# Six chained attentions: the first feed-forward layer of attentions 1 and 5, and q, k, v of attentions 2 and 4, as three float32r products

### What is the reference?

```python
# per attention: x [16,256,256], 16 heads of 16
q, k, v = x @ Wq.T, src @ Wk.T, src @ Wv.T
attn = softmax(q @ k.T / sqrt(16))
x = layernorm(x + (attn @ v) @ Wo.T)
# after attention 1
x = layernorm(x + tanh(x @ w1.T + b1) @ w2.T + b2)
# after attention 5
x = x + relu(layernorm(x) @ w1.T + b1) @ w2.T + b2
```

### Which lines change?

`weights` and the transposed inputs get a second view at the same addresses, typed float32r. Before its attention, VectorE splits the weights concerned: it copies them rounded to float32r (upper part) and writes source minus upper part in place (lower part); this takes 4 steps for the first layer in attentions 1 and 5, and 3 steps for q, k, v in attentions 2 and 4. For each unit ScalarE writes the transposed input rounded from the PSUM bank, and VectorE writes bank minus rounded part (new events "xtl" and "xfl"; in attention 5 ScalarE applies scale and bias twice, into a plain and a rounded buffer, and VectorE subtracts these). TensorE accumulates upper x upper, upper x lower and lower x upper in the same bank. A bank stays held until the lower part has been read, except in attention 5. Places in `PRE` and `POST` move by up to some units of a head pair.

```diff
+SPLIT_X = (2, 4)
+SPLIT_H = (1, 5)
...
-    2: [("xtr", 0, -15), ("pq", 0, -13.5), ("pql", 0, -9.8), ("pk", 0, -9.8), ("q0b", 0, -9.05),
+    2: [("xtr", 0, -15), ("xtl", 0, -14.4), ("pq", 0, -13.5), ("pql", 0, -12.8), ("pk", 0, -9.8),
...
-        ("lnB", 0, 20.5), ("xff", 0, 21.2), ("ff1", 0, 22.7), ("pb", 0, 22.95), ("ff1", 1, 23.5),
+        ("lnB", 0, 20.5), ("xff", 0, 21.4), ("xfl", 0, 21.8), ("pb", 0, 21.85), ("ff1", 0, 22.7),
...
+WSP = {1: (10, 4, 2), 2: (-38, 3, 8), 4: (-32, 3, 8), 5: (-32, 4, 8)}
...
+        if n % B == 0 and a in WSP:
+            for k in range(WSP[a][1]):
+                add(8 * n + WSP[a][0] + WSP[a][2] * k, "wsp", n, k)
...
-RELEASE = {"len": "e0", "pql": "pq", "pkl": "pk"}
+RELEASE = {"len": "e0", "pql": "pq", "pkl": "pk", "xtl": "xtr", "xfl": "xff"}
...
+                        elif a in SPLIT_X:
+                            lo, hi = w("qk"[qk] + str(a), D, weights_lo), upper_w("qk"[qk])
+                            x_hi, x_lo = xT_hi[:, rot], xT_lo[:, rot]
+                            for j in range(2):
+                                out, cut = bank[:, j * S:(j + 1) * S], slice(j * P, (j + 1) * P)
+                                for dk in range(2):
+                                    nc.tensor.matmul(out, hi[:, dk, cut], x_hi[:, dk, :], start=dk == 0, stop=False)
+                                    nc.tensor.matmul(out, hi[:, dk, cut], x_lo[:, dk, :], start=False, stop=False)
+                                    last = nc.tensor.matmul(out, lo[:, dk, cut], x_hi[:, dk, :], start=False, stop=dk == 1)
...
+                        if a in SPLIT_H:
+                            lo = w("u" + str(a), DF, weights_lo)
+                            for c in range(2):
+                                out, cut = bank[:, c * S:(c + 1) * S], slice((2 * i + c) * P, (2 * i + c + 1) * P)
+                                for dk in range(2):
+                                    nc.tensor.matmul(out, up_hi[dk][:, cut], xF_hi[:, dk, :], start=dk == 0, stop=False)
+                                    nc.tensor.matmul(out, lo[:, dk, cut], xF_hi[:, dk, :], start=False, stop=False)
+                                    last = nc.tensor.matmul(out, up_hi[dk][:, cut], xF_lo[:, dk, :], start=False, stop=dk == 1)
...
                         if kind == "xff" and a == 5:
-                            for dk in range(2):
-                                last = nc.scalar.activation(dst[:, dk, :], bank[:, dk * S:(dk + 1) * S], ACT.Identity,
-                                                            scale=col("gh", dk), bias=col("bh", dk))
+                            for part in (ot[:], xF_hi[:]):
+                                for dk in range(2):
+                                    last = nc.scalar.activation(part[:, dk, :], bank[:, dk * S:(dk + 1) * S], ACT.Identity,
+                                                                scale=col("gh", dk), bias=col("bh", dk))
...
+                    elif kind == "xtl":
+                        e = ("xtr", n, 0)
+                        bank = read_bank(e)
+                        dve.wait_ge(xT_rounded, nth(e, lambda m, j: attention(m) in SPLIT_X))
+                        out_of_bank(e, nc.vector.tensor_tensor(xT_lo[:, rot].rearrange("p a b -> p (a b)"), bank,
+                                                               xT_hi[:, rot].rearrange("p a b -> p (a b)").bitcast(F32), ALU.subtract))
...
+                    elif kind == "wsp":
...
+                        link(nc.vector.tensor_copy(hi, src))
+                        nc.vector.tensor_tensor(lo, src, hi.bitcast(F32), ALU.subtract).then_inc(w_split, 1)
```

More of the change, by code:

```diff
@@ L29 @@
 LAG = 7
+ALIGN = 32
+SPLIT_X = (2, 4)
+SPLIT_H = (1, 5)
 F32 = mybir.dt.float32
@@ L69 @@
 PRE = {
[L70 to L74, removed]
-    2: [("xtr", 0, -15), ("pq", 0, -13.5), ("pql", 0, -9.8), ("pk", 0, -9.8), ("q0b", 0, -9.05),
-        ("qin", 0, -8.95), ("pkl", 0, -8.9), ("pen", 0, -8.9), ("e0", 0, -8), ("len", 0, -7.2),
-        ("kin", 0, -4.4), ("kin", 1, -2), ("qin", 1, -1.55), ("pen", 1, -1.4), ("pvv", 0, 0.8)],
@@ L78 @@
-    3: [("ldn", 0, -17.8), ("xtr", 0, -14.8), ("ctr", 0, -14.3), ("pq", 0, -10.5), ("pql", 0, -9.8),
-        ("pk", 0, -9.6), ("pkl", 0, -9.55), ("q0b", 0, -8.1), ("e0", 0, -8), ("len", 0, -7.4),
[L80 to L83, removed]
@@ L84 @@
-    5: [("ldn", 0, -24.9), ("clnA", 0, -20.1), ("clnB", 0, -17.4), ("ctr", 0, -14.3), ("xtr", 0, -13.3),
+    0: [("ldt", 0, -16.1), ("pq", 0, -9.85), ("pen", 0, -7.85), ("pk", 0, -7), ("pk", 1, -5.5),
+        ("pq", 1, -3.6), ("pvv", 0, 0.2), ("pvt", 0, 5.9), ("pvt", 1, 6.55)],
+    1: [("ldt", 0, -18), ("xtr", 0, -15.65), ("pq", 0, -10.4), ("pql", 0, -9.6), ("pk", 0, -9.6),
+        ("pkl", 0, -9.55), ("kin", 0, -7.8), ("qin", 1, -7.4), ("qin", 0, -4.6), ("kin", 1, -2.2),
+        ("pvv", 0, 0.1)],
@@ new lines @@
+    2: [("xtr", 0, -15), ("xtl", 0, -14.4), ("pq", 0, -13.5), ("pql", 0, -12.8), ("pk", 0, -9.8),
+        ("q0b", 0, -9.05), ("qin", 0, -8.95), ("pkl", 0, -8.9), ("pen", 0, -8.9), ("e0", 0, -7.8),
+        ("len", 0, -7.2), ("kin", 0, -5.1), ("qin", 1, -2.05), ("kin", 1, -1.7), ("pen", 1, -1.6),
+        ("pvv", 0, 0.8)],
+    3: [("ldn", 0, -17.8), ("xtr", 0, -15), ("ctr", 0, -14.3), ("pq", 0, -10.5), ("pql", 0, -9.65),
+        ("pk", 0, -9.6), ("pkl", 0, -9.55), ("q0b", 0, -8.1), ("e0", 0, -8), ("len", 0, -7.4),
+        ("kin", 0, -5.9), ("pen", 0, -4.6), ("qin", 0, -3), ("qin", 1, -2.3), ("pen", 1, -1.7),
+        ("kin", 1, -1.3), ("pvv", 0, 1.5)],
@@ L85 @@
+    4: [("xtr", 0, -13.8), ("xtl", 0, -13), ("pq", 0, -10.6), ("pk", 0, -9.5), ("pql", 0, -9.05),
+        ("pkl", 0, -8.85), ("kin", 0, -8.4), ("qin", 0, -5.15), ("qin", 1, -4.1), ("kin", 1, -0.2),
+        ("pvv", 0, 1.8)],
+    5: [("ldn", 0, -24.9), ("clnA", 0, -19.9), ("clnB", 0, -17.4), ("ctr", 0, -14.3), ("xtr", 0, -13.3),
         ("pq", 0, -10.5), ("pql", 0, -9.3), ("pk", 0, -9.1), ("pkl", 0, -8.6), ("qin", 0, -6.2),
-        ("kin", 0, -3.6), ("kin", 1, -1.5), ("qin", 1, -0.4), ("pvv", 0, 0.4)],
+        ("kin", 0, -5.1), ("kin", 1, -1.3), ("qin", 1, -1.1), ("pvv", 0, 0.4)],
@@ L87 @@
 }
 POST = {
[L91 to L96, removed]
@@ L97 @@
-    2: [("otr", 0, 12.55), ("otr", 1, 16.15), ("res", 0, 19.05), ("lnA", 0, 21.7), ("lnB", 0, 23.1),
-        ("msk", 0, 28.7)],
+    0: [("otr", 0, 13.4), ("otr", 1, 17), ("pb", 0, 17.25), ("ott", 0, 18.1), ("opr", 0, 20.2),
+        ("lnA", 0, 20.4), ("lnB", 0, 27.85)],
+    1: [("pb", 0, 10.15), ("otr", 0, 15.3), ("otr", 1, 16), ("ott", 0, 18.1), ("opr", 0, 20.1),
+        ("lnA", 0, 20.6), ("lnB", 0, 21.3), ("xff", 0, 25), ("xfl", 0, 25.05), ("ff1", 0, 26.64),
+        ("pb", 1, 27.1), ("ff1", 1, 27.7), ("ff2a", 0, 28.5), ("ff1", 2, 30.05), ("ff2a", 1, 30.38),
+        ("ff1", 3, 31.2), ("ff2a", 2, 33.36), ("ff2", 0, 33.84), ("lnA", 1, 34.6), ("lnB", 1, 35.5),
+        ("msk", 0, 39.3)],
@@ L99 @@
+    2: [("otr", 0, 12.35), ("res", 0, 16.1), ("otr", 1, 16.15), ("lnA", 0, 21.9), ("lnB", 0, 24.1),
+        ("msk", 0, 31.2)],
     3: [("otr", 0, 14.1), ("res", 0, 16.45), ("otr", 1, 16.8), ("lnA", 0, 17.9), ("lnB", 0, 20),
[L100 to L103, removed]
+        ("xff", 0, 23.85), ("ff1", 0, 24.5), ("ff2", 0, 25), ("lnA", 1, 26.2), ("lnB", 1, 29.4),
+        ("lnA", 2, 32.4), ("lnB", 2, 33.8)],
@@ L104 @@
+    4: [("otr", 0, 16.1), ("otr", 1, 17.95), ("ott", 0, 18.8), ("opr", 0, 20.8), ("lnA", 0, 24.9),
+        ("lnB", 0, 37.8)],
     5: [("otr", 0, 13.5), ("otr", 1, 16), ("ott", 0, 17.3), ("opr", 0, 18.2), ("lnA", 0, 19.5),
-        ("lnB", 0, 20.5), ("xff", 0, 21.2), ("ff1", 0, 22.7), ("pb", 0, 22.95), ("ff1", 1, 23.5),
-        ("ff1", 2, 24.3), ("ff1", 3, 25.5), ("ff2a", 0, 26.28), ("ff2a", 1, 28.5), ("ff2a", 2, 28.76),
-        ("ff2", 0, 28.94), ("store", 0, 34.5)],
+        ("lnB", 0, 20.5), ("xff", 0, 21.4), ("xfl", 0, 21.8), ("pb", 0, 21.85), ("ff1", 0, 22.7),
+        ("ff1", 1, 23.5), ("ff1", 2, 24.3), ("ff1", 3, 25.3), ("ff2a", 0, 25.58), ("ff2a", 1, 28.5),
+        ("ff2a", 2, 28.76), ("ff2", 0, 28.94), ("store", 0, 34.5)],
@@ L164, in __init__ @@
             self.kinds.setdefault(kind, []).append(e)
-            if kind in RELEASE:
+            if kind in RELEASE and not (kind == "xfl" and attention(n) == 5):
                 del held[RELEASE[kind]]
@@ L178, in __init__ @@
                     held["ff2"] = bank
-                elif kind == "e0" or kind in ("pq", "pk") and attention(n) > 0:
+                elif (kind == "e0" or kind in ("pq", "pk") and attention(n) > 0
+                      or kind == "xtr" and attention(n) in SPLIT_X or kind == "xff" and attention(n) == 1):
                     held[kind] = bank
@@ L207, in sb, with placed_at, shared @@
             return ctx.enter_context(nc.sbuf_tensor(name, shape, dt))
+        def placed_at(name, shape, start):
+            return nc.alloc_sbuf_tensor_at(name, shape, F32R, offset=-(-start // ALIGN) * ALIGN)
+        def shared(name, shape, rounded):
```

(95 more changed lines are left out.)

### What did one profiled run look like?

One profiled execution on the slowest core, in us unless ns is written; L12 is line 12 of the kernel. 1 busy time (PEld: TensorE's weight loads), 2 busy tenths in 40 slices (PEclk: granted clock), 3 DMA queues, 4 the chain that ended last, 5 costly groups with the idle time before them and its releaser, 6 DMA issues.

```text
span 2774.8 us, 57360 instructions
## 1 busy us (share of the span) xinstructions
PE 2616.6 (94%) x22485; PEld 1933.6 (70%) x22528; DVE 1844.7 (66%) x3823; ACT 1249.6 (45%) x1809; POOL 941.9 (34%) x1158
## 2 busy tenths in 40 slices
PE   7999999999999999999988898998999999999999
PEld 4777777667777777766665666666677667777777
DVE  5666666565555555577776899999878875555552
ACT  1333333344444443344444555555555665555543
POOL 0011111243333333344333466566444442222221
PEclk9999999999999999999999999999999999999999
DMA  4210000112111111121222222222322221111210
GB/s 111 73 61 25 29 26 27 58 60 67 56 56 56 62 55 38 49 86 67 73 80 69 88 84 70 73 74 73 130 84 84 90 84 60 64 64 66 72 55 16
DMA packets 125922, 181.53 MB, mean 65 GB/s; under 512 B 39657, under 2 KB 45977, under 8 KB 125466
## 3 DMA queue, kind: packets, MB, share of 16 engines
q1 hardware_dynamic: 105178, 174.97, 18.2%
q0 software_dynamic: 20480, 2.91, 0.8%
HBM read 40.12 MB, written 4.19 MB: 16 GB/s over the span
## 4 chain that ended last, share of the span: by engine, by line
PE 82%; DVE 11%; ACT 3%; issue 3%; SPq 0%; DMA 0%; DVEq 0%; ACTq 0%
PE ps_pv L692 12%; PE ps_nat L523 10%; PE ps_misc L751 9%; PE ps_misc L625 9%; PE ps_st L544 9%; PE ps_misc L773 8%; PE ps_misc L651 5%; PE ps_misc L724 4%; DVE mx L1004 3%; ACT pt L838 3%; PE ps_nat L527 2%; PE ps_misc L703 2%; PE ps_misc L620 2%; PE ps_st L548 2%; PE ps_misc L741 2%
## 5 line engine op out<-in xcount | busy, mean ns | idle before, releaser
L1004 DVE TENSOR_REDUCE mx<-ps_nat 128x4 f32<-128x1024 f32 x640 | 781.4, 1221 | 441.8 <-PE ps_nat L523 314.1
L838 ACT ACTIVATE pt<-ps_st 128x1024 f32<-128x1024 f32 (+1 forms) x768 | 758.7, 988 | 605.0 <-PE ps_st L548 272.4
L1121 POOL DMA_DIRECT2D q_st<-shifts_t x640 | 377.5, 595 | 864.4 <-DVE shifts_t L1019 864.2
L544 PE MATMUL ps_st<-q_st,k_st 64*128 64x256 f32 (+1 forms) x2560 | 322.9, 330 | 66.2 <-ACT pt L838 66.1
L692 PE MATMUL ps_pv<-pt,vaug 128*32 128x256 f32 (+1 forms) x6144 | 369.6, 382 | 0.0
L544 PEld LDWEIGHTS ps_st<-q_st,k_st 64*128 64x128 f32 x2560 | 192.8, 186 | 248.6 <-issue 184.2
L1153 POOL TENSOR_TENSOR xn<-xn,tiles 128x512 f32<-128x512 f32 x128 | 163.9, 1281 | 407.2 <-DVE xn L893 406.5
L751 PE MATMUL ps_misc<-xF,weights 128*128 128x256 f32 x1152 | 283.0, 389 | 1.7 <-ACT xF L852 1.5
L523 PE MATMUL ps_nat<-k_st,q_st 64*128 64x256 f32 (+1 forms) x2560 | 269.9, 288 | 15.5 <-DVE mx L1004 11.1
L692 PEld LDWEIGHTS ps_pv<-pt,vaug 128*32 128x32 f32 x6144 | 182.6, 112 | 128.0 <-issue 18.6
L1145 POOL TENSOR_TENSOR rstd<-var,half_pow 128x2 f32<-128x2 f32 x144 | 101.8, 707 | 484.2 <-DVE var L889 482.9
(11 more groups left out here) (113 smaller groups left out, 3687.5 us busy)
## 6 DMA issues: line engine op xcount, KB each, us to landing
k_st<-qk SPq DMA_DIRECT2D x480, 128.0 KB, 2.1
q_st<-qk SPq DMA_DIRECT2D x480, 128.0 KB
q_st<-shifts_t POOLq DMA_DIRECT2D x640, 4.0 KB, 1.7
weights<-in_weights SPq DMA_DIRECT2D x19, 512.0 KB, 4.6
cT<-in_ctx_t SPq DMA_DIRECT2D x32, 256.0 KB, 2.7
cn<-in_ctx SPq DMA_DIRECT2D x32, 256.0 KB, 2.9
xT<-in_x_t SPq DMA_DIRECT2D x16, 256.0 KB, 2.9
xn<-in_x SPq DMA_DIRECT2D x16, 256.0 KB, 2.7
```

The source lines that it names most:

```text
L544: return nc.tensor.matmul(ps_st[:, j, kh, 0:S - q0], lhs, rhs, start=kh == first, stop=last)
L838: nc.scalar.activation(pt[:, g % PT_SLOTS, :, 0:used], ps_st[:].rearrange("p j a b -> p j (a b)")[:, :, 0:used], ACT.Exp, scale=SCALE).the ...
L1004: last = nc.vector.reduce_max(out, ps_nat[:], AX)
L1121: nc.gpsimd.dma_start(rows[:, b], shifts_t[32 * b:32 * b + 32, i, :]).then_inc(split_in[rot][i], 16)
```

### How fast was the old version?

| what | value |
|---|---|
| time, median of 3 runs | 2779.39 us (2774.38 to 2788.11) |
| profiled execution | 2776.6 us, span 2774.8 us |
| TensorE busy (PE) | 2616.6 us, 94% |
| TensorE weight loads (PEld) | 1933.6 us, 70% |
| VectorE busy | 1844.7 us, 66% |
| ScalarE busy | 1249.6 us, 45% |
| GpSimd busy | 941.9 us, 34% |
| granted clock of TensorE | 0.983 of full speed |
| chain of waits, by engine | PE 82%, DVE 11%, ACT 3%, issue 3% |

### What happened to the run time?

Faster: a run takes 1.2% less time than it did.

The changed kernel takes 2750.46 us, median of four runs (2740.27 to 2753.63), against 2781.19 us for the kernel before on the same chip: a ratio of 0.9878 with a 95% interval of 0.9854 to 0.9902, so about 31 to 34 us less. The profiled execution took 2750.22 us, span 2748.4 us.

A forecast was written before the change was run, and what follows sets the result against it. TensorE was taken to bound the kernel (82% of the span). Of 94 us saved, 2 x 27, 17 and half of 20 were counted, 81 us, less a few: about 2702 us, range 2655 to 2765.

The forecast's parts named there:

- the size of the saving: TensorE, 896 products in attentions 1, 2, 4 and 5: 480 ns each becomes 375, saving 105 ns, 94 us in all.
- nearly all of the saving was taken as time of the kernel: Of 94 us of TensorE saved in attentions 1, 2, 4 and 5, 81 us were counted as gain.
- "a few": Cost in us of the first splits and the longer wait before attention 5's first layer (two more ScalarE passes, one subtraction).
- the whole saving was counted: Attentions 1 and 5: VectorE has slack, so the whole gain counts, 2 x 27 us.
- 17 us were forecast: Attention 2: 17 of the 20 us saved there were counted as gain.
- half of the gain was expected to go to VectorE: Attention 4: VectorE is already 84% busy, so half of the 20 us gain is lost to it.
- The way to the other side: Float32r weight load does not hide; three products take 495 ns against 480; about 2815 us; slower given 0.08.

### Why the prediction had the direction right and the size wrong

The kernel became faster, as forecast, but by 31 us where 77 were forecast; the time lies near the upper end of the range that was given. The main cause of the gain is the one that was named: TensorE bounds the stages, and three float32r products take less of it than one float32 product. With the new places alone, all products left plain, the kernel took 2795.8 us, with the products as well 2750.46 us: 45 us come from the products. Leaving one of the three products out of the first layers took another 59 us off, 116 ns for each of 512, so TensorE time there is paid nearly in full.

What failed first was the size of the saving, and in it the cost of the three new products. The prediction put 480 ns for an old product, 375 ns for the three new ones and 105 ns for the saving, 94 us in all. The old cost was right: 476 ns on average over all 896. The three new ones take 399 ns, so the saving is 76 ns, 68 us in all. The two sides had not been taken alike. The 480 ns came from a step of 1.92 us between products of other kinds and held the change-overs at both of its ends; the 375 ns were three times a pace of 120 to 130 ns, with no change-over added. The pace was even better than that, 118 ns, but a new step between the same neighbours takes 1.61 us, 404 ns for three. Taken alike, the saving is 77 ns between these neighbours (480 less 404) and 78 ns without any change-over (432 less 354).

The second step that failed was one that was left out: the moved places were taken as free. Alone they cost 17 us. They shorten attention 1 by 17 us and lengthen attention 4 by 25.5 us, since there the second keys of a unit were placed behind the next unit's first keys, whose issue waits for older scores; SyncE issues in order, and TensorE idled up to 2.6 us at a time. 16 of the 25.5 us are idle time, the other 9 are the same records at a lower granted clock (0.98 against 1.00). Putting that one transfer back ahead took attention 4 of the changed kernel from 335.4 to 320.2 us, and the kernel to 2727.96 us.

The third was that nearly all of the saving was taken as time of the kernel. In the profiled executions the span fell by 26 us: TensorE's busy time by 48 us where the products saved 68, and its idle time rose by 22 us. The missing 20 us of busy time go with the clock: TensorE was at 1.2 GHz for 138 us in place of 92, and there the new records follow at 0.21 us in place of 0.12, so that 46 us cost some 20. That is an estimate; no run changes the clock alone. Of the 46 us, 20 lie in attention 0 and differ between executions with the same events there; the 14 and 8 us more in attentions 3 and 5 came again in the profiled run with that one transfer put back ahead. Why the clock fell there was not tried. Of the idle time, 12 us are the wait for the keys in attention 4. 9.0 us are five waits in attention 5 for the lower part of the first layer's input, 4.8 of them in the last 50 us, where TensorE has no other unit left to work on; "a few" had been put on this, and it is the longer chain of four ScalarE passes and a subtraction.

By stages, in attentions 1 and 5 the whole saving was counted, 27 us each. The products saved 22 and 16 us of TensorE there, and the stages fell by 12 and 9 us from the places alone to both. Part of what attention 1 lacks stands under attention 2, which holds the end of its first layer: there 17 us were forecast and 15 met, 14 of them by the products. In attention 4 half of the gain was expected to go to VectorE. From the places alone to both, attentions 3 and 4 fell by 11.7 us, nearly all that its products save; but against the kernel before, with the keys in time, the two stages take 732 us in place of 731. Waits for VectorE's maximum in attention 4, 7.7 us in place of 2.1, are just under half of that loss; part of the rest is the clock in attention 3, 34 us at 1.2 GHz in place of 20, and what remains was not taken apart.

The way to the other side, a float32r product paced at the 165 ns of a pair of score products, did not occur: they follow each other at 118 ns.

### What carries over to other kernels?

Where a saving is a small difference between two costs, take both alike, from start to start: either both as bare paces, or both as whole steps with the neighbours that they will have. A whole step set against a bare pace gave 105 ns here where 76 were saved. When a change also moves events in a shared list, price the moves: look on each in-order queue for an item that waits and now stands ahead of one that is needed sooner. An idle engine for which the profile names no releaser, ahead of an instruction that needs a transfer, points there. Compare the granted clock by stage as well: here TensorE's busy time fell by 48 us where its products had become 68 us shorter.

### What did the runs show of the hardware?

A 128-row float32r product with 256 moving columns follows the last at 118 ns, though its weight load lasts 188 ns in its own record. Records of line 816 in the changed kernel (duration in ns, smallest, median, largest):

```profile
L816 PEld LDWEIGHTS ps_misc<-xF_hi,up_hi x512: 186/188/330, 609.4 to 2737.4; 128*128 128x128 f32 x171
L816 PE MATMUL ps_misc<-xF_hi,up_hi x512: 278/281/582, 609.4 to 2737.5; 128*128 128x256 f32 x171
```

Loads of following products overlap, so a load longer than the time between products did not set the pace. In one step of attention 1 they start 0.12 us apart and last 0.19:

```profile
794.49 0.19 PEld L817 LDWEIGHTS ps_misc<-xF_hi,weights_lo 128*128 128x128 f32 x1
794.61 0.19 PEld L818 LDWEIGHTS ps_misc<-xF_lo,up_hi 128*128 128x128 f32 x1
```

The float32r load is as long as a float32 load (190 ns as a mean in the kernel before) and about twice a bfloat16 load (98 ns there). The Trainium skill, page "TensorE: Matmul & The Clock Gate", section "Weight-path perf modes — Fast Weight Load (FWL) and DoubleRow", says that the faster load is on when 128 weights are loaded and the type is not FP32; the two lengths agree if float32r counts as FP32 there, and no run here takes that apart.

TensorE's clock in the first stage differs between executions. The windows of the changed kernel and, below, of the changed kernel with attention 4 as it was before, whose list is the same there (stretch, length, busy us and records of PE, PEld, DVE, ACT and POOL, granted share of the 2.4 GHz clock, share of the DMA engines, GB/s):

```profile
30.00:37.00 7.00, 4.87 (x32) 2.88 (x30) 4.71 (x5) 0.00 (x0) 0.00 (x0) 1.00 0.10 35
37.00:64.00 27.00, 25.12 (x108) 16.41 (x110) 8.35 (x12) 4.52 (x5) 0.00 (x0) 0.50 0.04 11
```

```profile
30.00:37.00 7.00, 5.41 (x34) 3.37 (x32) 4.71 (x6) 0.00 (x0) 0.00 (x0) 1.00 0.18 65
37.00:64.00 27.00, 24.21 (x165) 16.75 (x166) 13.25 (x18) 5.67 (x7) 0.00 (x0) 0.81 0.19 46
```

After a stretch in which TensorE was busy 4.87 and 5.41 of 7 us, waiting for VectorE's maximum in between, the first run stayed at 1.2 GHz for 27 us and did 108 records; the second had 2.4 GHz for most of it and did 165. Attention 0 lasted 550.0 against 543.7 us. Over whole runs of the changed kernel the spread goes the same way, 2740.27 us at a mean granted clock of 0.981 and 2753.63 us at 0.976. What decides it was not tried.
